# Attention scores and row maxima written as four 32-column products instead of one 128-column product

**Profile.** The page is one execution under the profiler, slowest core; times in us unless marked ns, Lnnn a source line. Parts: engine busy times, 40 slices in busy tenths (PEclk is TensorE's granted clock), DMA queues, the critical chain, the costliest instruction groups (busy, mean ns, idle before and its releaser), DMA issues.

```text
span 853.6 us, 14939 instructions
## 1 busy us (share of the span) xinstructions
PE 790.1 (93%) x4849; PEld 346.9 (41%) x4849; DVE 617.5 (72%) x919; ACT 510.8 (60%) x979; POOL 93.1 (11%) x122
## 2 busy tenths in 40 slices
PE   7987899999999899999998999999999989647996
PEld 5644233333334333333342333334333321537995
DVE  5778698888888688888886888888888810575541
ACT  3363567777776477777665777776677788200321
POOL 5155300000001000000010000000000000301542
PEclk9999899999999999999999999999999999857998
DMA  8746206000001000000010000000000000980121
GB/s 270 158 121 168 71 1 216 8 14 20 1 20 51 23 2 20 1 20 1 19 51 23 2 20 2 20 15 27 31 1 2 1 2 4 373 313 13 31 39 19
DMA packets 33871, 46.75 MB, mean 55 GB/s; under 512 B 4097, under 2 KB 28365, under 8 KB 33373
## 3 DMA queue, kind: packets, MB, share of 16 engines
q1 hardware_dynamic: 31405, 41.71, 16.3%
q0 software_dynamic: 1536, 2.10, 1.5%
q10 hardware_dynamic: 848, 1.90, 0.6%
HBM read 33.58 MB, written 9.93 MB: 51 GB/s over the span
## 4 chain that ended last, share of the span: by engine, by line
PE 83%; DVE 4%; DMA 3%; ACT 3%; issue 3%; POOL 2%; SPq 2%; ACTq 0%; DVEq 0%; POOLq 0%
PE psum L1137 24%; PE psum L1128 23%; PE psum L1061 21%; PE psum L1243 4%; PE psum L1253 3%; PE psum L1089 2%; ACT p_ring L901 1%; PE psum L984 1%; PE psum L1203 1%; DVE mx L1358 1%; DMA dl<-in_fside 1%; PE psum L1076 1%; PE psum L1082 1%; DMA q_st<-p_ring 1%; POOL p_ring L669 1%
## 5 line engine op out<-in xcount | busy, mean ns | idle before, releaser
L1358 DVE TENSOR_REDUCE mx<-psum 128x1 f32<-128x802 f32 (+1 forms) x512 | 487.9, 986 | 104.2 <-PE psum L1061 100.0
L901 ACT ACTIVATE p_ring<-psum 128x512 f32<-128x512 f32 x832 | 441.7, 602 | 190.4 <-PE psum L1128 189.7
L1128 PE MATMUL psum<-q_st,k_st 101*128 101x512 bf16 x832 | 271.3, 386 | 11.4 <-DMA q_st<-m_rows 5.6
L1061 PE MATMUL psum<-k_st,q_st 99*128 99x401 bf16 (+1 forms) x1024 | 261.7, 339 | 7.3 <-issue 5.0
L1137 PE MATMUL psum<-p_ring,v_sb 128*32 128x512 f32 x1664 | 223.0, 607 | 0.0
L1128 PEld LDWEIGHTS psum<-q_st,k_st 101*128 101x128 bf16 x832 | 78.5, 99 | 193.9 <-ACT p_ring L901 145.2
L1061 PEld LDWEIGHTS psum<-k_st,q_st 99*128 99x128 bf16 x1024 | 86.4, 98 | 169.7 <-DVE mx L1358 76.7
L735 POOL TENSOR_TENSOR ve<-mv,eps_sb 128x2 f32<-128x2 f32 (+1 forms) x10 | 1.9, 192 | 631.5 <-DVE mv L1411 631.4
L947 ACT ACTIVATE hT<-psum,b_sb 128x128 f32<-128x128 f32 x64 | 17.4, 382 | 80.3 <-PE psum L1243 80.3
L1137 PEld LDWEIGHTS psum<-p_ring,v_sb 128*32 128x32 f32 x1664 | 33.5, 108 | 67.2 <-ACT p_ring L901 39.8
L1385 DVE RECIPROCAL rden<-psum 128x16 f32<-128x16 f32 x16 | 4.1, 257 | 41.1 <-PE psum L1076 40.0
(11 more groups left out here) (151 smaller groups left out, 505.8 us busy)
## 6 DMA issues: line engine op xcount, KB each, us to landing
k_st<-in_w SPq DMA_DIRECT2D x6, 1024.0 KB, 10.7
q_st<-qparts SPq DMA_DIRECT2D x84, 64.0 KB, 2.3
wslot<-in_w SPq DMA_DIRECT2D x4, 1024.0 KB, 8.8
k_st<-kparts SPq DMA_DIRECT2D x18, 208.0 KB, 4.4
qparts<-p_ring SPq DMA_DIRECT2D x6, 384.0 KB, 4.6
x_res<-in_x SPq DMA_DIRECT2D x4, 512.0 KB, 9.0
out_x<-x_res SPq DMA_DIRECT2D x4, 512.0 KB, 3.0
xn_rows<-xn SPq DMA_DIRECT2D x4, 512.0 KB, 2.9
```

The lines of the kernel that those rows point to most:

```text
L901: act.activation(p_ring[:, p_place(g, s), hh, :], st[:, ST_PLACE[n], :], ACT.Exp).then_inc(exp_done, 1)
L1061: ins = pe.matmul(w[:, c, 0:n], q_st[0:R_MAX, g, hh, t * P:(t + 1) * P], k_st[0:R_MAX, g * HG + hh, lo + c * n:lo + (c + 1) * n], start=Tr ...
L1128: pe.matmul(st[:, ST_PLACE[n], :], k_st[0:R_ALL, g * HG + hh, s * P:(s + 1) * P], q_st[0:R_ALL, g, hh, :], start=True, stop=True).then_inc ...
L1358: dve.tensor_reduce(mx[:, t * HG + hh, half:half + 1], w[:, :, 0:HALF[half][1]], AX.XY, ALU.max) \
```

**Starting point.**

- median of 3 runs: 857.1 us (857.09 to 860.63)
- the profiled execution's own time, and its span: 855.36 us, 853.6 us
- mean granted TensorE clock: 0.963 of full speed
- TensorE (PE) busy, matmuls: 790.1 us, 93%, 4849 instructions
- weight loads (PEld): 346.9 us, 41%, 4849 instructions
- VectorE (DVE): 617.5 us, 72%
- ScalarE (ACT): 510.8 us, 60%
- chain that ended last: PE 83%; value products 24%, scores 23%, maxima 21% of the span

**Computes.**

```python
q = _split_heads(query @ Wq.T + bq)
k = _split_heads(key @ Wk.T + bk)
v = _split_heads(value @ Wv.T + bv)
scores = jnp.einsum('bhqd,bhkd->bhqk', q, k)
scores = scores * tau[:, :, None, None] + delta[:, None, None, :]
scores = scores / jnp.sqrt(jnp.asarray(DK, scores.dtype))
p_attn = jax.nn.softmax(scores, axis=-1)
x = jnp.einsum('bhqk,bhkd->bhqd', p_attn, v)
x = x.transpose(0, 2, 1, 3).reshape(query.shape[0], -1, H * DK)
return x @ Wo.T + bo
```

**Change tried.** A score and each product of a maximum are written as four products, each with 32 columns of the weights (keys for a score, queries for a maximum) and the same moving operand, into the four quarters of the output's partitions. The maxima made ahead of the units keep the one product of 128 columns, and so do the turns, the output projection and the logits.

```diff
-            def maxima(b, g, k, w):
+
+            def in_columns(place, weights, moving):
+
+                for lo in range(0, P, HSLOT):
+                    ins = pe.matmul(place[lo:lo + HSLOT, :], weights[:, lo:lo + HSLOT], moving, start=True, stop=True)
+                return ins
+
+            def maxima(b, g, k, w, columns=True):
...
                 for c in range(2):
-                    ins = pe.matmul(w[:, c, 0:n], q_st[0:R_MAX, g, hh, t * P:(t + 1) * P],
-                                    k_st[0:R_MAX, g * HG + hh, lo + c * n:lo + (c + 1) * n], start=True, stop=True)
+                    queries = q_st[0:R_MAX, g, hh, t * P:(t + 1) * P]
+                    keys = k_st[0:R_MAX, g * HG + hh, lo + c * n:lo + (c + 1) * n]
+                    if columns:
+                        ins = in_columns(w[:, c, 0:n], queries, keys)
+                    else:
+                        ins = pe.matmul(w[:, c, 0:n], queries, keys, start=True, stop=True)
                 ins.then_inc(w_ready, 1)
...
-                pe.matmul(st[:, ST_PLACE[n], :], k_st[0:R_ALL, g * HG + hh, s * P:(s + 1) * P], q_st[0:R_ALL, g, hh, :],
-                          start=True, stop=True).then_inc(st_ready, 1)
+                in_columns(st[:, ST_PLACE[n], :], k_st[0:R_ALL, g * HG + hh, s * P:(s + 1) * P], q_st[0:R_ALL, g, hh, :]) \
+                    .then_inc(st_ready, 1)
...
-                maxima(0, 0, k, ring(PRO_USES, PRO_PARITY, k))
+                maxima(0, 0, k, ring(PRO_USES, PRO_PARITY, k), columns=False)
...
-                maxima(0, 1, k, ring(PRO_USES, PRO_PARITY, P1_USES + 1 + k))
+                maxima(0, 1, k, ring(PRO_USES, PRO_PARITY, P1_USES + 1 + k), columns=False)
```

**Effect.** Change in run time: -4.3%.

The changed kernel takes 819.28 us (816.76 to 822.47, 4 runs) against 857.1 us: ratio 0.9566, 95% interval 0.9532 to 0.9599, so 34 to 40 us faster. The profiled execution spans 820.8 us at a mean granted clock of 0.962; before it was 853.6 us at 0.963. These two lie 32.8 us apart and the medians 37.8, as the profiled execution before (855.36 us) was quicker than the four timed ones of its kernel and the one after (822.47 us) was the slowest of its four.

What follows compares the result with a forecast made beforehand. TensorE was taken to set the pace where the change acts. 37 us removed less 10 us added is 27 us; less 3 us for VectorE's waits, 24 us saved: 833 us, range 810 to 880.

Steps and rivals of the forecast that it cites:

- The main cause: Around each group of value products, entering and leaving the 32-column mode costs TensorE time; removing this saves 37 us.
- The price: Entering and leaving the 32-column mode around a group of value products costs about 0.09 + 0.10 = 0.19 us.
- New pairs of changes: Switches around uses staying in full mode: 15 turns of outputs, 14 of maxima, 24 of post-processing; 10 us added.
- 27 net: Saving in us before VectorE waits: 37 us removed at 195 groups of value products, less 10 us of added switches.
- The last unit: The last attention unit runs at ScalarE's pace and gains nothing.
- The 3 us allowed for new waits on VectorE: With a unit at 38 us VectorE would be near 89% busy, so 3 us come off the saving.
- The way to the other side: Each of 116 groups per unit costs 0.03 us more from lagging starts: 52 us added, 882 us; slower given 0.26.

**Why the forecast had the cause right and the gain too small.**

The forecast was 24 us saved, 833 us; measured was 819.28 us, 37.8 us saved.

**The main cause** is as forecast. TensorE set the pace (busy 100 of 100 us from 300 to 400 us). The value products, which apply the softmax weights to the values, use 32 columns of the array each, side by side, and each change between them and products of another width cost TensorE about 0.1 us: 0.09 into a group of them and 0.13 out of it where the trace shows one, and 0.10 on the mean in a unit at full clock, which went from 37.9 to 35.5 us as 24 of its 26 changes went. The change made scores and maxima as narrow, and 318 of 394 such changes in the 15 units with maxima went: 318 x 0.11 = 35 us, and the measured gain is 37.8 us (34 to 40 by its interval). Three experiments bear it out. With two products of 64 columns for each wide one, narrower but not equal to the value products, the kernel took 870.75 us against 859.56 before the change, so no gain at all. With the maxima alone narrowed it took 894.53 us, since scores and maxima then alternate between the widths. And 119 tiny products added to the changed kernel cost 25.4 us more at 128 columns than at 32; in a unit at full clock that was 0.09 us for each change.

**What a change looks like.** In the kernel before, the weights of the next products start to load only when those products start, 0.99 us after the value products began. In the changed kernel they start 0.17 to 0.19 us ahead, and the value products hold the engine 0.86 us. The Trainium skill, TensorEngine Tiling (Array Packing), Key Properties, says that changing the tiling mode drains TensorE; the trace agrees, as no load runs ahead across the changes shown. How much of the 0.09 and 0.13 us is the emptying of the array and how much the load that is no longer hidden, no run here separates.

**The price was set too low.** The forecast took 0.09 us into the value products and 0.10 out of them, 0.19 together, with the second figure worked out as a difference from an estimate of the streaming time, 0.89 us. It was 0.13: the same group holds TensorE 0.99 us before and 0.86 after. So a pair costs 0.22 us.

**New pairs of changes were counted too many.** The forecast charged 53 pairs, 10 us, for the uses that keep wide products, and 14 of these were the turns of the maxima. But those have only 8 columns of weights, and the kernel before shows them beside the value products without a change between. Timeline of TensorE in the kernel before, a score, the turn and the value products behind it:

```profile
326.56 0.38 PE L1128 MATMUL psum<-q_st,k_st 101*128 101x512 bf16 x1
326.87 0.33 PE L1069 MATMUL psum<-ident_bf,m_parts 128*8 128x128 bf16 x3
326.99 0.63 PE L1137 MATMUL psum<-p_ring,v_sb 128*32 128x512 f32 x3
327.04 0.22 PE L1069 MATMUL psum<-ident_bf,m_parts 128*8 128x128 bf16 x1
```

The turn waits for the score (0.31 us after it instead of 0.22), and the value products start among its four products: the change of width lies ahead of the turn, and none behind it. One of the 15 turns of the outputs that it charged lies in the last unit, outside the 15 with maxima. The trace after has 76 changes, 38 pairs, left in the 15 units, not 53 pairs: 14 at turns of the outputs and 24 at the post-processing.

**With both put right** the forecast's sum is 318 x 0.11 = 35 us instead of 27 net. The last unit, forecast to gain nothing as ScalarE sets its pace, gained 2.2 us (29.2 to 27.0 from copy to copy; 24 changes went there). ScalarE was busy 24.0 of those 29.2 us before and TensorE 25.9. The 3 us allowed for new waits on VectorE were of the right size at most: the 14 units between the copies lost 296 changes, 32.6 us at 0.11, and gained 30.5 us, while VectorE rose from 84% to 91% busy. Whether the 2.1 us between them are such waits is not shown: at 0.10 us a change, the price in a unit at full clock, 296 changes are 29.6 us and nothing is left for waits. In the two profiled executions, 32.8 us apart, these 30.5 and 2.2 us are nearly the whole; the rest up to the 37.8 us of the medians is spread between runs.

**The way to the other side did not come.** It was that the four products of a score do not start together and that the lag is paid each time, with 882 us (a little above the top of the forecast's own range of 810 to 880 us). In the changed kernel one score's four narrow products start at 308.0 and last 378 to 380 ns each, the group as a whole 0.39 us, as one wide product did; the next product starts 0.22 us after, as before.

**What to carry to other kernels.**

Where some products must be narrow (here 32 columns, four side by side), look at what stands between them: in a stream that TensorE sets, each change of width cost about 0.10 us, so a wide product written as four narrow ones with the same moving operand can be worth it, though it does no less work. Do it to all neighbours or to none, with the same width: narrowing one of two alternating kinds alone cost 35 us, and the form with 64 columns gave nothing. Count the changes along the written order, by the width of the weights and not by what the product is for, and take the price from two groups of the trace, one at a change and one without, in a stretch at full clock.

**What was not expected of the hardware.**

Four products of 32 columns and 512 moving columns cost no more than one of 128, although TensorE's records rose from 4849 to 10201 matmuls and as many loads: 0.39 us against 0.38 to 0.39 for a score. The loads of 32 columns took 97 ns on the mean, those of 128 columns 98 to 99. A product with 8 columns of weights counts as narrow: the value products started 0.12 us after it began, while its last part was still to come.
